# The rounding of the second tile of each feed-forward pair as sums in PSUM, made by TensorE and copied by ScalarE

### What does this kernel compute?

```python
def fake_quant_nvfp4(x, global_scale):
    xb = x.reshape(sh[:-1] + (sh[-1] // BLOCK, BLOCK))      # blocks of 16
    amax = jnp.max(jnp.abs(xb), axis=-1, keepdims=True)
    sc = jnp.clip(amax / FP4_MAX * global_scale, 0.0, FP8_MAX)
    sc8 = sc.astype(jnp.float8_e4m3fn).astype(jnp.float32)
    dq = sc8 / global_scale
    safe_dq = jnp.where(dq == 0.0, 1.0, dq)
    a = jnp.clip(jnp.abs(xb) / safe_dq, 0.0, FP4_MAX)
    q = jnp.sign(xb) * _FP4_VALS[jnp.digitize(a, _FP4_MIDS)]  # 0, .5, 1, 1.5, 2, 3, 4, 6
    return (q * dq).reshape(sh)
...
gate_out = nvfp4_linear(x, gate_w, s_in[0])
up_out = nvfp4_linear(x, up_w, s_in[0])
hidden = jax.nn.silu(gate_out) * up_out
return nvfp4_linear(hidden, down_w, s_in_down[0])
```

### What does the change do?

The second tile of a pair (a = 1) no longer gets t + m and m - (t + m) on DVE. DVE only makes m = max(mag, FP4_SHIFT) in bf16, in place in `mag`, and counts `larger`. PE makes t + m - m in f32 in PSUM bank `wide[:, 0]`, half a tile (512 columns) at a time, by three matmuls: the f32 identity on t, the bf16 identity on m, and a bf16 identity times -1 on m. ACT copies the sum times -1 into `r16`. DVE clips the second tile after the maxima of the next pair, in `scales(p + 1)`, and POOL's `product` waits for each tile's clip. The inputs' transposes of pairs 2 to 6 move to bank `wide[:, 1]`. The idle products before `hidden_T(k-2, 0)` fall from 14 to 0 for k = 2 to 6, the 6 ahead of `up(k, 1)` go; those at k = 7 and later stay and write to `scores`.

```diff
@@ xT_ps
-        xT_ps = wide[:, 0].bitcast(BF16)[:, 0:2 * D].rearrange("p (a c t) -> p a c t", a=2, c=NE)
+        def xT_ps(p):
+            return wide[:, 0 if p < 2 else 1].bitcast(BF16)[:, 0:2 * D].rearrange("p (a c t) -> p a c t", a=2, c=NE)
+        round_ps, RC = wide[:, 0], FF // 2
@@ POOL
                 def product(p):
-                    pool.wait_ge(s["clipped"], p + 1)
                     wait(pool, s["hT_ps"], 2 * p - 2)
                     for a in range(2):
+                        pool.wait_ge(s["clipped"], 2 * p + a + 1)
@@ DVE
+                    dve.tensor_scalar(minus_identb[:], identb[:], -1.0, None, ALU.mult)
...
                     link(dve.tensor_reduce(b_amax[:, 0:HBK], blocks(unit[:, p % 2]), AX.X, ALU.max, apply_absolute_value=True))
+                    if p > 0:
+                        rounded_second(p - 1)
...
+                def clipped(a):
+                    c = slice(a * FF, (a + 1) * FF)
+                    dve.tensor_scalar(r16[:, c], r16[:, c], FP4_MAX, -FP4_MAX, ALU.min, ALU.max).then_inc(s["clipped"], 1)
                 def rounded(p):
-                    for a in range(2):
-                        c = slice(a * FF, (a + 1) * FF)
-                        dve.wait_ge(s["mag"], 2 * p + a + 1)
-                        last = dve.scalar_tensor_tensor(out=unit_t[:, c], in0=mag[:, c], scalar=FP4_SHIFT,
-                                                        in1=unit_t[:, c], op0=ALU.max, op1=ALU.add)
-                    link(last)
-                    wait(dve, s["qh"], 2 * p)
-                    link(dve.scalar_tensor_tensor(out=r16, in0=mag, scalar=FP4_SHIFT, in1=unit_t,
+                    first, second = slice(0, FF), slice(FF, HC)
+                    dve.wait_ge(s["mag"], 2 * p + 1)
+                    link(dve.scalar_tensor_tensor(out=unit_t[:, first], in0=mag[:, first], scalar=FP4_SHIFT,
+                                                  in1=unit_t[:, first], op0=ALU.max, op1=ALU.add))
+                    dve.wait_ge(s["mag"], 2 * p + 2)
+                    dve.tensor_scalar(mag[:, second], mag[:, second], FP4_SHIFT, None, ALU.max).then_inc(s["larger"], 1)
+                    wait(dve, s["qh"], 2 * p - 1)
+                    link(dve.scalar_tensor_tensor(out=r16[:, first], in0=mag[:, first], scalar=FP4_SHIFT, in1=unit_t[:, first],
                                                   op0=ALU.max, op1=ALU.subtract))
-                    dve.tensor_scalar(r16, r16, FP4_MAX, -FP4_MAX, ALU.min, ALU.max).then_inc(s["clipped"], 1)
+                    clipped(0)
+                def rounded_second(p):
+                    dve.wait_ge(s["round_read"], 2 * p + 2)
+                    clipped(1)
@@ ACT
+                def rounded_copy(p, c):
+                    act.wait_ge(s["round_ps"], 2 * p + c + 1)
+                    wait(act, s["qh"], 2 * p)
+                    act.activation(r16[:, FF + c * RC:FF + (c + 1) * RC], round_ps, ACT.Identity, scale=-1.0
+                                   ).then_inc(s["round_read"], 1)
...
                 for k in range(1, NPT + 2):
+                    if 2 <= k <= NPT:
+                        rounded_copy(k - 2, 0)
                     if k < NPT:
                         gated(k, 0)
+                    if 2 <= k <= NPT:
+                        rounded_copy(k - 2, 1)
@@ PE
+                def rounding(p, c):
+                    cols = slice(FF + c * RC, FF + (c + 1) * RC)
+                    pe.wait_ge(s["t"], 2 * p + 2)
+                    wait(pe, s["round_read"], 2 * p + c)
+                    pe.matmul(round_ps, identf[:], unit_t[:, cols], start=True, stop=False, skip_group_check=True)
+                    pe.wait_ge(s["larger"], p + 1)
+                    pe.matmul(round_ps, identb[:], mag[:, cols], start=False, stop=False, skip_group_check=True)
+                    pe.matmul(round_ps, minus_identb[:], mag[:, cols], start=False, stop=True, skip_group_check=True
+                              ).then_inc(s["round_ps"], 1)
...
                 for k in range(1, NPT + 2):
+                    if 2 <= k <= NPT:
+                        rounding(k - 2, 0)
                     if k < NPT:
                         gate(k, 0)
+                    if 2 <= k <= NPT:
+                        rounding(k - 2, 1)
...
                     if k >= 2:
-                        idle_products((14 if k < NPT else 10) if k <= NPT else 5, wide[:, 0], gateT[:, 0, 0:512])
+                        if k == NPT:
+                            pe.wait_ge(s["silu"], 2 * NPT)
+                        idle_products((0 if k < NPT else 10) if k <= NPT else 5, scores[:, 0], gateT[:, 0, 0:512])
...
                     if k < NPT:
-                        idle_products(6 if k >= 2 else 0, wide[:, 0], gateT[:, 0, 0:512])
                         up(k, 1)
```

More of the change, by code:

```diff
@@ L81, in decoder_layer @@
         identb = keep("identb", [P, P], BF16)
+        minus_identb = keep("minus_identb", [P, P], BF16)
         q_w = keep("q_w", [P, 3, 2 * FF], BF16)
@@ L316, in decoder_layer @@
             "bv_parts", "w_sb", "consts", "x_var", "x_rstd", "x_shift", "x_norm", "x_amax", "x_dq", "x_inv", "x_t", "x_mag", "x_sum", "x_r", "x_q",
-            "xT_ps", "xT", "gate_ps", "up_ps", "silu", "hidden", "inv", "t", "mag", "clipped", "qh",
+            "xT_ps", "xT", "gate_ps", "up_ps", "silu", "hidden", "inv", "t", "mag", "larger", "round_ps", "round_read", "clipped", "qh",
             "hT_ps", "hT", "d_ps", "out")}
@@ L468, in units @@
                     pool.wait_ge(s["inv"], p + 1)
-                    wait(pool, s["clipped"], p)
+                    wait(pool, s["clipped"], 2 * p)
                     if p == 0:
@@ L1091, in input_T_copy @@
                     wait(act, s["up_ps"], 2 * p)
-                    act.copy(xT[:], xT_ps).then_inc(s["xT"], 1)
+                    act.copy(xT[:], xT_ps(p)).then_inc(s["xT"], 1)
                 def gated(p, a):
@@ L1528, in x_T @@
                         wait(pe, s["wide_read"], wide_uses.value())
+                    if p == 2:
+                        pe.wait_ge(s["inv"], 1)
                     for a in range(2):
                         for c in range(NE):
-                            last = pe.transpose(xT_ps[:, a, c, :], qx[:, 2 * p + a, c * P:(c + 1) * P], identb[:])
+                            last = pe.transpose(xT_ps(p)[:, a, c, :], qx[:, 2 * p + a, c * P:(c + 1) * P], identb[:])
                     last.then_inc(s["xT_ps"], 1)
@@ L1724, in _ @@
                     if k > NPT:
-                        idle_products(7, wide[:, 0], gateT[:, 0, 0:512])
+                        idle_products(7, scores[:, 0], gateT[:, 0, 0:512])
                     if k >= 2:
```

### Where does the old version spend its time?

How to read it: one execution, slowest core, us unless ns; L and a number is a source line. 1 busy time by engine, 2 the same in 40 slices (tenths; PEclk the granted TensorE clock), 3 DMA queues, 4 the chain that set the end, 5 groups by cost and what they waited for, 6 DMA issues and landing times. The chain is left out here.

```text
span 600.1 us, 14852 instructions
## 1 busy us (share of the span) xinstructions
PE 533.0 (89%) x6166; PEld 381.3 (64%) x6166; DVE 515.0 (86%) x673; ACT 333.5 (56%) x569; POOL 339.8 (57%) x262
## 2 busy tenths in 40 slices
PE   7889999999899999999999999998999678787856
PEld 6667777777567777777667666766676343343433
DVE  5787889898888887898888898888899998999996
ACT  4655776676465555655665656555565544454431
POOL 3201423333257567757978879768789765565530
PEclk9999999999999999999999999999999898999978
DMA  8910000000110100110011101100100000000011
GB/s 212 312 42 3 2 3 3 2 2 4 37 38 1 47 17 29 47 46 19 29 46 46 31 18 46 46 23 25 46 9 10 2 16 1 0 19 19 18 35 36
DMA packets 16645, 20.78 MB, mean 35 GB/s; under 512 B 2821, under 2 KB 14322, under 8 KB 16578
## 3 DMA queue, kind: packets, MB, share of 16 engines
q1 hardware_dynamic: 14800, 19.18, 10.7%
q10 hardware_dynamic: 1778, 0.66, 0.5%
HBM read 16.16 MB, written 1.84 MB: 30 GB/s over the span
## 5 line engine op out<-in xcount | busy, mean ns | idle before, releaser
L419 POOL TENSOR_TENSOR work<-work,rden 125x1792 f32<-125x1792 f32 x48 | 172.2, 3588 | 3.8
L998 ACT ACTIVATE work<-scores 125x896 f32<-125x896 f32 x96 | 88.8, 982 | 94.4 <-PE scores L1398 93.1
L708 DVE TENSOR_REDUCE negmax<-scores 125x112 bf16<-125x1792 f32 x48 | 97.2, 2024 | 26.3 <-PE scores L1388 25.5
L716 DVE TENSOR_REDUCE den<-work 125x56 f32<-125x896 f32 x96 | 102.1, 1064 | 9.0 <-ACT work L998 8.5
L417 POOL TENSOR_TENSOR rden<-rden,stays 125x112 f32<-125x112 f32 x48 | 22.0, 458 | 77.1 <-DVE rden L721 77.0
L1398 PE MATMUL scores<-negmax,identb 125*125 125x448 bf16 x192 | 46.7, 366 | 17.2 <-DVE negmax L708 14.4
L1388 PE MATMUL scores<-qz,kT 32*125 32x224 f32 x768 | 49.8, 373 | 1.9 <-ACT work L998 1.1
L1424 PE MATMUL head_out<-work,v 125*32 125x112 f32 x1536 | 48.5, 265 | 0.1
L1495 PE MATMUL wide<-ctxT,ck 128*128 128x375 f32 x128 | 48.4, 499 | 0.0
L1509 PE MATMUL wide<-cv,ctxT 128*125 128x256 f32 x192 | 46.8, 379 | 0.0
L621 DVE TENSOR_REDUCE a_mpad<-scores 112x8 bf16<-112x896 f32 x32 | 33.5, 1092 | 15.4 <-PE scores L1290 15.1
(11 more groups left out here) (237 smaller groups left out, 1159.4 us busy)
## 6 DMA issues: line engine op xcount, KB each, us to landing
ctx_sb<-in_ctx SPq DMA_DIRECT2D x16, 375.0 KB
mask_sb<-in_mask_Bx1xSxS_if SPq DMA_DIRECT2D x16, 164.1 KB, 5.5
xsx<-in_x SPq DMA_DIRECT2D x4, 448.0 KB, 10.0
out_x<-ores SPq DMA_DIRECT2D x6, 256.0 KB, 2.2
a_raw_w<-in_L_ffn_gate_w SPq DMA_DIRECT2D x1, 1024.0 KB, 6.7
a_raw_w<-in_L_ffn_up_w SPq DMA_DIRECT2D x1, 1024.0 KB, 10.1
a_raw_w<-in_L_ffn_down_w SPq DMA_DIRECT2D x1, 1024.0 KB, 12.1
xt<-xsx SPq DMA_DIRECT2D x4, 112.0 KB, 2.2
```

Of the source, the lines that this page charges most:

```text
L419: pool.tensor_tensor(ex2[0:KP, kc], ex2[0:KP, kc], over, ALU.mult).then_inc(s["prob"], 1)
L708: dve.tensor_reduce(negmax[0:KP, :], scores[0:KP, :, 0:4 * TOK].rearrange("p j (h t) -> p t j h", h=4), AX.XY, ALU.max, negate=True).then_ ...
L716: link(dve.tensor_reduce(den[0:KP, kc, half], ex2[0:KP, kc, :, half, :].rearrange("p g t s -> p t g s"), AX.XY, ALU.add))
L998: act.activation(ex2[0:KP, kc, 4 * i:4 * i + 4].rearrange("p (j m) t s -> p j m s t", m=NE), scores[0:KP, 2 * i:2 * i + 2, 0:4 * TOK].rear ...
```

### What were the times without the change?

| | us |
|---|---|
| median of 3 runs | 605.13 (604.84 to 606.75) |
| the profiled execution | 601.83 |
| its span, first to last instruction | 600.1 |
| PE busy | 533.0 |
| DVE busy | 515.0 |
| POOL busy | 339.8 |
| ACT busy | 333.5 |
| mean granted TensorE clock | 0.98 |

### What happened to the run time?

Faster: a run takes 1.4% less time than it did.

The changed kernel takes 597.15 us (median of 4 runs, 594.75 to 597.62); beside it the kernel before took 605.07. The ratio is 0.9855 [0.9824, 0.9887]: 1.45% or some 8 us faster. The forecast was 598.1.

A forecast was written before the change was run, and what follows sets the result against it. The loop was taken as bound by two nearly equal routes, DVE's work and maxima to rounding. Six steps x 1.65 - 0.7 = 9.2 us, less 2.2 for the clock, gives 605.13 - 7.0 = 598.1 us; range 594.5 to 602.6.

The forecast's parts named there:

- What bounds: Feed-forward loop: closed by two nearly equal routes, all of DVE's work, and maxima, scales, `units`, second magnitude, rounding.
- The sum for DVE: DVE in step k = 6: 2.30 us taken off, 0.43, 0.16 and 0.06 added, so 1.65 us less per step.
- POOL: Steps k = 2 to 5: an input operation may start `units` 0.25 us late, counted three times, 0.7 us in all.
- PE and ACT: Rounding chain of a step: second copy ends near 14.5 us, 0.4 us ahead of the second clip's deadline.
- Hidden, barely: Added matmuls and copies of a step finish 0.4 us before the second clip needs them, so stay off the path.
- The clock: PE in the loop without idle products: three falls, two at 0.6 us and one at 1.0, costing 2.2 us.
- PE runs cold: Rival: clock at 1.2 GHz in nearly every loop step, six cold steps cost 20.4 us: 616.3 us; 7%.
- The second clip waits: Rival: ACT's copies end 1 us past the deadline each time, DVE loses 6 x 1: 602.4 us; 16%.
- The max is slow: Rival: DVE's max over 1024 bf16 values takes 1.23 us, gain 4.8 us less: 602.9 us; 4%.
- Warm throughout: Rival: f32 matmuls keep PE busy, no clock falls, last down products 1.6 us less: 594.3 us; 15%.
- POOL or the transposes bound: Rival: second tile's product or the transposes bound POOL and PE, half a microsecond a step: 601.1 us; 3%.

The follow-up runs named there:

- e5: The changed kernel with the max of the second tile made twice on DVE: 599.18 us, ratio 0.9897.
- e9: The changed kernel plus four idle products at either side of the second tile's transposes and six ahead of the rounding in k = 3 and 5: 593.61 us.
- e8: The changed kernel, unchanged, run again for a second profile: 595.41 us, ratio 0.9847.
- e2: The kernel before without the 14 and the 6 idle products of k = 2 to 6: 604.68 us, ratio 0.9990.
- e6: The changed kernel with the f32 identity product of each half tile issued twice on PE: 598.66 us, ratio 0.9897.
- e1: The kernel before plus only the one DVE instruction that makes `minus_identb`: 605.07 us, ratio 1.0001.
- e11: The kernel before plus 32 idle products of 128 columns in the first attention's gap near 30 us: 602.10 us, ratio 0.9954.

### Why was the prediction right?

**What bounds.** Two routes of nearly the same length, DVE's work and maxima, `units`, magnitude, rounding: e5 confirms it, with one for one.

**The sum for DVE**, 1.65 a step, came out as 1.85 (k = 6: 14.27 to 12.42 in e9). The short instructions were charged with their full duration and a start (0.43 + 0.03); where the next one does not depend on them it starts 0.34 to 0.35 behind. That is about 0.1 for the max and 0.1 for the second clip. The max itself took 426 ns, as L850 in the earlier trace rows said. The Trainium skill (VectorE: DVE Perf Modes, the TRN2 errata) made it an estimate of 0.33, which the duration in the trace does not bear out. The same section says that this row is too low for a single instruction and puts the measured fixed part at about 150 cycles instead of 58, which gives an estimate of 0.42; with that the trace agrees.

**POOL**, 0.25 in each of three steps: e9 gains 1.54, 1.54 and 1.59 in k = 2, 4 and 5 against 1.84 and 1.85 in k = 3 and 6, so 0.3 each. In e9 these are the steps in which `units` had to wait for POOL itself: in k = 2 the reciprocal L819 ends at 506.82 and `units` (L479) starts 0.33 later, right behind the input operation,

```profile
506.13 1.06 POOL L464 TENSOR_TENSOR x_t<-x_unit,b_inv 128x512 f32<-128x512 f32 x1
...
507.15 3.83 POOL L479 TENSOR_TENSOR work<-unit,b_inv 128x1024 f32<-128x1024 f32 x2
```

while in k = 6 it starts 0.08 behind L819 (561.61 and 561.69). k = 3 has an input operation too, but its reciprocal ends only after it, and POOL is free by then.

Not foreseen was that k = 1 has no late clip and so gains 0.34 more (2.18), which the rest pays back with 0.33. In all 6 x 1.85 - 0.9 = 10.2 for the forecast's 9.2.

**PE and ACT.** What follows the f32 product of 512 columns starts 0.91 to 0.94 us after it at full clock (1.0 was taken), ACT's copy from f32 takes 0.60 (0.57 was taken from a bf16 row), and the copies beat the deadline by 0.2 us at most, not 0.4. "Hidden, barely" holds: no clip waited in e9.

**The clock.** Three slow stretches and 2.2 us were forecast. The profile has four, which cost 2.4, and e8 five, which cost 1.8. In the first profile two of the four, at 500 and 510, cost 0.07 together. The one from 523 on met `up(3, 1)` and then the rounding and cost 0.49 in k = 3 and 1.26 in k = 4; the one at 554 met the rounding and cost 0.62 in k = 6. The reasoning from the earlier trace rows, that the new schedule repeats the gaps of 504 to 508, was right, and so was the kind of price; that 3 stretches at the prices taken come near 4 at those found is in part luck. Sum: 10.2 - 2.4 = 7.8, forecast 9.2 - 2.2 = 7.0. In the second comparison the kernels lay 9.35 apart, which the forecast misses by 2.3.

**The step that failed** is the last, from the sum to a profiled execution: "The profiled execution, 601.83 with span 600.1, becomes about 594.8". It was 597.09. That took the 3.3 us between the profiled execution and the median for a constant, while it was the luck of one execution, in the clock ahead of the loop: of the 4.0 us by which the changed kernel's maxima came later, 2.8 arose in the first attention and 1.2 at the end of the second. The forecast of the median was not touched by it, since both medians contain the usual case.

**The rivals.** *PE runs cold*: no; the mean clock of a step was 0.75 (k = 3) to 1.00, and e2 shows that even 0.73 leaves the steps of before nearly as they were. *The second clip waits*: in two of six steps, 2.0 us, behind slow stretches alone. *The max is slow*: no. *Warm throughout*: not by itself; it took e9's idle products, and then came to 593.6 where 594.3 had been said. *POOL or the transposes bound*: no.

**What stays open.** What lets one execution come out of the gap near 30 us at full clock and most at half was not found; only that products in the gap remove it. The totals of e5 and e6 came out below what was expected, e6 by 3 us. Its steps explain part of that (two waits that did not come), and both expectations started from 597.15, while the changed kernel run again gave 595.41; with 4 runs each it is not settled to a microsecond. The move of the inputs' transposes to the other bank was not tried by itself.

### What carries over to other kernels?

Where DVE sets the pace and PE has room, an addition and a subtraction can be moved into PSUM as products with the identity and its negative: here 2.8 us of PE and 1.2 of ACT for 1.85 of DVE a step. It pays only if the result is asked for late; put the instruction that consumes it behind a piece of work that does not need it, and work out the slack step by step. A chain with 0.2 us of slack or less makes TensorE's clock matter where it did not before, so look at the gaps that such a change opens, and fill them; and before one profiled execution is set against another, look how it lies among the runs' times.

### What did the runs show of the hardware?

- TensorE's clock fell after stretches in which PE was partly busy: 0.62 of 2.00 us at 522 to 524, then 0.79 at 524 to 526 with 0.50 granted. From 521.1 to 525.2 PE ran nothing there but the 8 transposes of `hidden_T`, 0.62 us.
- The gap near 30 us (0.00 busy over 30 to 32) was followed by 1.00 in one execution and 0.53 in another, of kernels that are the same up to there but for one DVE instruction, which e1 shows to be without effect on the time. The Trainium skill (TensorE: Matmul & The Clock Gate, Part 1) says that the slow clock is the default and that activity releases it; filler products did hold the clock here (e9: 1.00 over 500 to 560; e11: 2.7 us less, and 10 runs within 2.1 us where the kernel before had 15 within 4.7).
- An f32 product of 512 columns is two records. At full clock what follows it starts 0.91 to 0.94 us after it, and 0.86 where it stands behind another f32 product (e6); the bf16 products behind follow 0.22 apart.
- A DVE instruction of 0.43 us (1024 bf16 values) delays an independent successor by 0.34 and a dependent one by 0.46.
